# Attention and a mixture of experts in one kernel: row maxima 20 steps ahead instead of 40, twelve weight buffers, written-out loops and a shared last stage

## The chip, the cores and the metric

The kernel runs on one core of a Trainium2 chip. The metric is the time of one launch on the device in microseconds (us). The engines are TensorE (PE, with its weight loads as PEld), VectorE (DVE), ScalarE (ACT), GpSimd (POOL) and SyncE (SP); each works through its own instructions in order and waits on semaphores for the others. SP issues the plain DMAs, POOL the indirect ones.

## What is computed

```python
def _L0_attn_ref(x, WQ, bQ, ...):                     # x: (2, 2048, 256), 16 heads of 16
    scores = jnp.einsum('bhqd,bhkd->bhqk', q, k) / jnp.sqrt(jnp.float32(D_K))
    scores = scores + rel_bias.transpose(2, 0, 1)[None]          # relative positions, clipped at 511
    scores = jnp.where(causal[None, None], scores, -jnp.inf)
    out = jnp.einsum('bhqk,bhkd->bhqd', jax.nn.softmax(scores, axis=-1), v)
    return out.transpose(0, 2, 1, 3).reshape(b, t, d) @ WO.T + bO

def _L0_ffn_ref(x, Wr, W1, b1, W2, b2):               # 48 experts of 4 slices, 128 tokens each
    vals, idx = jax.lax.top_k((xf @ Wr.T).T, cap)
    w = jax.nn.softmax(vals, axis=-1)
    h = jax.nn.gelu(jnp.einsum('ecd,esdm->ecsm', xf[idx], W1) + b1[:, None], approximate=False)
    y = (jnp.einsum('ecsm,esmk->ecsk', h, W2) + b2[:, None]).reshape(E, cap, D) * w[..., None]
    return jnp.zeros_like(xf).at[idx.reshape(-1)].add(y.reshape(-1, D))

x = _layernorm(x + _L0_attn_ref(x, ...)); x = _layernorm(x + _L0_ffn_ref(x, ...))
```

The 4096 tokens are two sequences of 2048. All is float32 at the outside.

## The kernel before

Six stages follow one another.

**Projection** (to about 132 us). Q, K and V of all tokens are made and written to DRAM, Q and K split into bf16 parts.

**Attention.** The 32 heads are worked in 8 groups of 4 (`GROUPS`, `HG`). A group has 40 steps: query blocks `qb` 0 to 3 of 512 rows, and for each of them 4, 8, 12 or 16 key tiles `kt` of 128 (`SCORE_STEPS`, `GROUP_STEPS`). The last four steps of a block are on the diagonal and get narrower: 512, 384, 256, 128 queries. In a step TensorE makes the scores of 4 heads (L1188), adds the bias near the diagonal with small matmuls (L1202), ScalarE takes the exponentials of two halves (L690), and one step later TensorE multiplies them with the values (L1238).

The exponentials need each row's maximum first. It is found in a pass of its own: TensorE makes the scores once more with the queries as rows (`max_scores`, L1227), and VectorE reduces them, with the bias of `bq_sb` added where it matters (L860) and without (L864). A step's maxima have the widths of the same step's scores. When a block is done, VectorE negates the maxima (L870), POOL splits them into three bf16 parts (`split_max`, L577 to L584), TensorE turns them (`turn_max`, L1244), VectorE copies them (L877), and SP writes them to DRAM and reads them back as three more rows of Q (`max_rows`, L410 and L413). The scores of the block wait for this (`mrow_loaded`). The maxima of group g+1 are made beside the scores of group g, step for step, so the first group's maxima stand alone in a lead of 40 steps, and group 7 has none beside it. The rows of a block are turned in the first step of the next block, the output of a block (`turn_output`, `normalise`) in the second. Maxima, turned rows and turned outputs share three PSUM banks in a ring (`ring_places`, `ring_bank`). Groups 1 to 6 are a loop of three turns with two groups each on TensorE, VectorE and ScalarE; SP has its own loop of two turns, and POOL loops over the blocks. `phase` is SP's order of one group: rows of maxima, attended blocks out, the biases and values of the next group, and, once the maxima of the own group are done (`negmax_done`), the 2 MB of `bq_sb` and the Q and K of the group after next.

**Output projection, first norm, router logits**, then **top-k** on VectorE alone (L982 to L989).

**Experts.** Weights are loaded into 4 buffers (`expert_load`: four transfers for W1 and one for W2, 256 KB each), the first four during attention, then each as soon as the expert that had the buffer is through (`yT_ready`). For expert e TensorE computes the hidden layer (`hidden`, L1388: 32 matmuls), turns the tokens of e+1 (`turn_tokens`, L1377), turns the outputs of e-2 (L1411) and multiplies the second layer of e-1 (`outputs`, L1402). ScalarE does the Gelu (L749), VectorE the copies and the gate (`scale_y`, L1060) into 2 buffers `y_sb`. POOL copies the indices, gathers tokens four experts ahead (L623) and adds the outputs into DRAM with an indirect DMA (`scatter`, L637); each scatter waits for the one before to land. In POOL's order the gather of e+4 stands just ahead of the scatter of e.

**Last stage.** Eight chunks of 512 tokens are loaded into 4 buffers, VectorE makes the statistics (L1092, L1095), ScalarE the roots (L759), VectorE the scaling (L1105), SP stores.

```python
def scale_y(e, n):                                   # L1054
    if not (isinstance(e, int) and e < 2):
        dve.wait_ge(s["scattered"], 16 * (e - 1))
```

Of the kernel before, what the change touches and what calls it, by code (L numbers as in the profile page):

```python
# [23 lines left out]
P = 128  # L24
# [28 lines left out]
WLOADS = S + 1  # L53
PAIR = 2 * P
PAIRS = T // PAIR
FBUF, FT = 4, 4
# [3 lines left out]
GROUP_STEPS = 40  # L60

# [24 lines left out]
def ring_places(first_rows, rows, first_out, out, has_max, shift):  # L86

    order = []
    for qb in range(NQB):
        for kt in range(4 * (qb + 1)):
            if has_max:
                order += [(qb, kt, h) for h in range(HG)]
            if kt == 0 and (rows if qb else first_rows):
                order.append(("rows", qb))
            if kt == 1 and (out if qb else first_out):
                order.append(("out", qb))
    return {key: ((r + shift) % 3, order[r - 3] if r >= 3 else 3 - r) for r, key in enumerate(order)}  # L100

BEFORE = ring_places(False, True, False, False, True, 0)
FIRST = ring_places(True, True, False, True, True, len(BEFORE))
STEADY = ring_places(True, True, True, True, True, 0)
LAST = ring_places(True, False, True, True, False, 0)
# [10 lines left out]
def moe_layer(nc, x, WQ, bQ, WK, bK, WV, bV, WO, bO, table, Wr, W1, b1, W2, b2, out):  # L117
    ctx = ExitStack()
    with ctx:
# [6 lines left out]
        def dram(name, shape, dt):  # L126
# [48 lines left out]
            w_loaded0 w_loaded1 w_loaded2 w_loaded3 idx_copied idx_kept gathered0 gathered1 gathered2 gathered3 small_copied  # L175
            xg_turned xg_copied h_ready gelu_done yT_ready yT_copied y2_ready y2_scaled scattered
            acc_loaded0 acc_loaded1 acc_loaded2 acc_loaded3 fin_bn fin_aggr fin_var fin_rstd fin_std fin_done fin_stored""".split()
# [15 lines left out]
        w_loaded = [s[f"w_loaded{n}"] for n in range(NBUF)]  # L193
        gathered = [s[f"gathered{n}"] for n in range(NBUF)]
        acc_loaded = [s[f"acc_loaded{n}"] for n in range(FBUF)]
# [23 lines left out]
        w1_sb = sb("w1_sb", [P, NBUF, S, DT, M], F32)  # L219
        w2_sb = sb("w2_sb", [P, NBUF, S, 2 * KO], F32)  # L220

        with ExitStack() as st:
# [7 lines left out]

            Q0 = sa("Q0", [P, HG, T], BF16)
# [9 lines left out]
            bk_sb = sa("bk_sb", [P, 2, 2, BKW], F16)  # L242
# [32 lines left out]
        idx_c = sc("idx_c", [P, NBUF, 1], U32)  # L275
# [8 lines left out]
        y_sb = sc("y_sb", [P, 2, D], F32)  # L284
        fin_in = sc("fin_in", [P, FBUF, FT, D], F32)
        fin_out = sc("fin_out", [P, FBUF, FT, D], F32)
        fstats = sc("fstats", [P, 2, FT, 6], F32)
        fmv = sc("fmv", [P, 2, FT, 2], F32)
        fvar = sc("fvar", [P, 2, FT], F32)
        fstd = sc("fstd", [P, 2, FT], F32)  # L290
        frstd = sc("frstd", [P, 2, FT], F32)
# [3 lines left out]
        def expert_load(sp, e, n):  # L295

            for sl in range(S):
                sp.dma_start(w1_sb[:, n, sl, :, :],
                             W1[bass.ds(e, 1), sl].rearrange("e (t p) m -> p (e t) m", p=P)).then_inc(w_loaded[n], 16)
            sp.dma_start(w2_sb[:, n, :, :],  # L300
                         W2[bass.ds(e, 1)].rearrange("e s (p j) k -> p (e s) (j k)", p=P)).then_inc(w_loaded[n], 16)

        @block.sync
        def _(sp):
# [34 lines left out]
            def load_bias_k(hg, p):  # L339

                for side in range(2):
                    for part in range(2):
                        sp.dma_start(bk_sb[64 * side + 32 * part:64 * side + 32 * part + 32, p, :, :],
# [79 lines left out]
            def phase(g, hg, p):  # L423
# [5 lines left out]
                for qb in range(NQB):  # L429
                    if qb == 0:  # L430
                        max_rows(g, p, NQB - 1)
                        if has_before:
                            store_att(g - 1, hg - 1 + p, 1 - p, NQB - 1)
                            if has_next:

                                sp.wait_ge(s["pv_done"], GROUP_STEPS * g)
                                load_bias_k(next_hg, 1 - p)
                                load_values(next_hg, 1 - p)
# [1018 lines left out]
```

## Time and profile before

| | |
|---|---|
| median of 3 runs | 1703.63 us (1703.35 to 1707.6) |
| the profiled execution | 1704.93 us, its span 1703.1 us |
| PE busy | 1431.1 us, 84% of the span |
| DVE, ACT, POOL busy | 1096.2, 742.0, 241.1 us |
| granted TensorE clock, mean | 0.908 of full speed |
| DMA | 200.55 MB, mean 118 GB/s |

Busy time is the union of an engine's instructions. Matmuls are pipelined, so a busy PE can still be waited for by nobody or be slower than it could be. The granted clock has two levels, 1.2 and 2.4 GHz, shown as 0.50 and 1.00; a stretch that has both stands in between. In a row of the time line, the bracket names what ended the idle time before it.

### The profile page before, as it was taken

The numbers are of one execution on the slowest core, as the hardware profiler recorded it, in microseconds if no ns is written. First come the engines' busy times: TensorE is split into PE (matmuls) and PEld (weight loads), VectorE is DVE, ScalarE is ACT, GpSimd is POOL, SyncE is SP. The second block draws the span as 40 slices with busy tenths as digits, with TensorE's granted clock in tenths as the row PEclk, the third lists the DMA queues.
The fourth block names the chain that finished last, engine by engine and source line by source line (L and its number), as shares of the span: only waits on it lengthen the run. The fifth ranks groups of instructions, "written<-read, shape, count | busy, mean of one in ns | idle before, by whom it ended". The sixth has DMA issues, their size and how long they took to land.

```text
span 1703.1 us, 36927 instructions
## 1 busy us (share of the span) xinstructions
PE 1431.1 (84%) x12032; PEld 672.1 (39%) x12032; DVE 1096.2 (64%) x3118; ACT 742.0 (44%) x1186; POOL 241.1 (14%) x381
## 2 busy tenths in 40 slices
PE   6888999999999899999899999897900099998980
PEld 4451133333333233333333333223700098888870
DVE  5559978778788688778678778201789822222226
ACT  2440045555556455555456556574400044444430
POOL 3332000000000000000000000001300134444440
PEclk9995589999999999999999999998955599999995
DMA  6999500311312212303203200002630069899966
GB/s 211 338 350 280 190 6 5 117 54 46 91 43 73 66 39 74 95 9 91 78 9 91 80 5 5 8 8 72 216 111 0 7 197 255 253 260 255 258 162 203
DMA packets 199015, 200.55 MB, mean 118 GB/s; under 512 B 30320, under 2 KB 188016, under 8 KB 197776
## 3 DMA queue, kind: packets, MB, share of 16 engines
q1 hardware_dynamic: 189648, 186.01, 35.5%
q0 software_dynamic: 9216, 12.59, 4.0%
q8 instruction: 88, 1.44, 0.4%
q14 instruction: 63, 0.52, 0.1%
HBM read 145.56 MB, written 57.14 MB: 119 GB/s over the span
## 4 chain that ended last, share of the span: by engine, by line
PE 52%; DMA 14%; DVE 14%; issue 10%; ACT 6%; POOL 2%; POOLq 0%; SPq 0%; DVEq 0%; ACTq 0%
PE banks L1188 14%; PE banks L1227 14%; PE banks L1238 13%; DMA summed<-y_sb,idx_s 13%; ACT probs L690 5%; PE banks L1202 5%; DVE dump L860 4%; DVE top_i L985 2%; DVE top_v L982 2%; DVE logits L989 2%; POOL parts L569 2%; PE banks L1322 2%; PE banks L1388 2%; DVE mpart L864 1%; PE banks L1250 1%
## 5 line engine op out<-in xcount | busy, mean ns | idle before, releaser
L690 ACT ACTIVATE probs<-banks 128x1024 f32<-128x1024 f32 (+3 forms) x640 | 538.6, 893 | 501.9 <-PE banks L1202 408.7
L860 DVE CUSTOM_DVE_ANT_0 dump<-banks,bq_sb 128x512 f32<-128x512 f32 (+3 forms) x896 | 519.5, 630 | 114.7 <-PE banks L1227 113.4
L1227 PE MATMUL banks<-K,Q 96*128 96x512 bf16 (+3 forms) x1280 | 473.1, 378 | 16.5 <-issue 9.8
L1188 PE MATMUL banks<-Q,K 99*128 99x512 bf16 (+3 forms) x1280 | 402.9, 352 | 19.4 <-ACT probs L690 15.3
L1238 PE MATMUL banks<-probs,Vs 128*32 128x512 f32 (+3 forms) x2560 | 300.3, 541 | 0.2 <-ACT probs L690 0.2
L1227 PEld LDWEIGHTS banks<-K,Q 96*128 96x128 bf16 x1280 | 125.0, 98 | 361.0 <-DVE mpart L860 199.9
L864 DVE TENSOR_REDUCE mpart<-banks 128x1 f32<-128x512 f32 (+3 forms) x384 | 190.1, 551 | 68.0 <-PE banks L1227 67.0
L1388 PE MATMUL banks<-xgT,w_sb 128*128 128x128 f32 x1536 | 198.1, 289 | 1.2 <-DVE xgT L1041 1.2
L1388 PEld LDWEIGHTS banks<-xgT,w_sb 128*128 128x128 f32 x1536 | 189.0, 200 | 10.3 <-issue 10.3
L1188 PEld LDWEIGHTS banks<-Q,K 99*128 99x128 bf16 x1280 | 119.5, 98 | 183.4 <-ACT probs L690 122.5
L749 ACT ACTIVATE hid<-banks,b_c 128x128 f32<-128x128 f32 x384 | 108.4, 372 | 129.6 <-PE banks L1388 129.4
L1041 DVE COPY xgT<-banks 128x256 f32<-128x256 f32 x48 | 20.4, 425 | 188.3 <-PE banks L1377 188.3
L577 POOL CAST m_parts<-negm 128x16 bf16<-128x16 f32 x32 | 6.3, 198 | 897.7 <-DVE negm L870 897.7
L1202 PE MATMUL banks<-bk_sb,flip 64*32 64x512 f16 (+3 forms) x3584 | 105.4, 304 | 0.0
L1367 PE MATMUL banks<-ident,top_v 48*128 48x48 f32 x1 | 0.3, 339 | 115.7 <-DVE rev L1001 115.7
L637 POOL DMA_INDIRECT summed<-y_sb,idx_s x48 | 76.5, 1594 | 132.9 <-DMA summed<-y_sb,idx_s 106.3
L1238 PEld LDWEIGHTS banks<-probs,Vs 128*32 128x32 f32 x2560 | 50.4, 108 | 90.1 <-issue 82.3
L881 DVE COPY o_sb<-banks 128x512 f32<-128x512 f32 x32 | 22.0, 688 | 88.0 <-PE banks L1238 88.0
L860 DVE DVE_READ_ACCUMULATOR2_ANT mpart<- 128x1 f32 x896 | 73.8, 82 | 0.0
L1163 PE MATMUL banks<-xT,WT 128*128 128x512 f32 x128 | 61.1, 633 | 13.7 <-ACT xT L671 13.7
L1202 PEld LDWEIGHTS banks<-bk_sb,flip 64*32 64x32 f16 x3584 | 31.0, 89 | 64.1 <-issue 59.0
L1402 PE MATMUL banks<-hid,w_sb 128*64 128x128 f32 x768 | 55.7, 290 | 0.0
(131 smaller groups left out, 1043.4 us busy)
## 6 DMA issues: line engine op xcount, KB each, us to landing
w_sb<-L_ffn_W SPq DMA_DIRECT2D x240, 256.0 KB
bq_sb<-bias_wide SPq DMA_DIRECT2D x8, 2048.0 KB, 8.8
Q<-q_split SPq DMA_DIRECT2D x32, 384.0 KB, 3.7
K<-k_split SPq DMA_DIRECT2D x32, 384.0 KB, 4.6
v_groups<-v_st SPq DMA_DIRECT2D x8, 1024.0 KB, 5.9
Vs<-v_groups SPq DMA_DIRECT2D x8, 1024.0 KB, 5.3
q_split<-parts SPq DMA_DIRECT2D x16, 384.0 KB, 4.3
k_split<-parts SPq DMA_DIRECT2D x16, 384.0 KB, 3.5
```

The source lines that it names most:

```text
L637: nc.gpsimd.indirect_dma_start(out=acc_dram, out_offset=bass.IndirectOffsetOnAxis(ap=idx_s[:, n, :], axis=0), in_=y_sb[:, n % 2], in_offse ...
L690: nc.scalar.activation(probs[:, kt % 2, half, :, q0:QB], ps[:, 2 * half:2 * half + 2, q0:QB], ACT.Exp).then_inc(s["exp_done"], 1)
L749: nc.scalar.activation(hid[:, n % 2, j, :], ps[:, 2 + 2 * (n % 2) + j // 4, (j % 4) * P:(j % 4 + 1) * P], ACT.Gelu, bias=b1_c[:, n, j:j + ...
L860: V.tensor_tensor_reduce(out=dump[:, place, 0:width], in0=bank[:, 0:width], in1=bq_sb[:, p, h, col:col + width][:, ::-1], scale=1.0, scala ...
L864: V.reduce_max(dst, bank[:, 0:width], AX.X).then_inc(s["max_done"], 1)
L1163: last = mm(ps[:, 2 + j, :], lhsT=WT[:, j // 2, it, (j % 2) * P:(j % 2 + 1) * P], rhs=xT[:, u, it, :], start=it == 0, stop=it == DT - 1)
L1188: last = mm(ps[:, h, q0:QB], lhsT=Ks[p][0:ROWS + MROWS, h, kt * P:(kt + 1) * P], rhs=Qs[p][0:ROWS + MROWS, h, qb * QB + q0:(qb + 1) * QB], ...
L1202: last = mm(ps[k0:k0 + 32, h, q0:q0 + band], lhsT=flip[64 * (h % 2):64 * (h % 2) + 64, :], rhs=bk_sb[64 * (h % 2):64 * (h % 2) + 64, p, h ...
L1227: mm(ring_bank(g - 1, (qb, kt, h))[:, 0:(hi - lo) * P], lhsT=Qs[p][0:ROWS, h, i * P:(i + 1) * P], rhs=Ks[p][0:ROWS, h, lo * P:hi * P], sta ...
L1238: last = mm(ps[32 * h:32 * h + 32, 6, q0:QB], lhsT=Vs[:, p, kt, h, :], rhs=probs[:, kt % 2, h // 2, h % 2, q0:QB], start=kt == 0, stop=kt ...
L1388: last = mm(ps[:, 2 + 2 * (n % 2) + m // 4, (m % 4) * P:(m % 4 + 1) * P], lhsT=w1_sb[:, n, sl, it, :].rearrange("p (c j) -> p c j", j=2)[: ...
L1402: last = mm(ps[64 * side:64 * side + 64, 1, h * P:(h + 1) * P], lhsT=w2_sb[:, n, sl, j * KO:(j + 1) * KO], rhs=hid[:, n % 2, 2 * sl + j, : ...
```

## The change

- **Attention.** `AHEAD = 20`: in step t of group g the maxima of step t+20 are made, which is the second half of the same group (t under 20) or the first half of the next (t from 20 on). The lead has 20 steps. `ROWS_AT` and `OUT_AT` list in which step rows and outputs of which block are turned. `phase` has a new order, and its load of `bq_sb` stands ahead of the rows of block 3.
- **Loops.** The loops of attention and experts on all engines are written out.
- **Experts.** 12 weight buffers: 3 filled during attention, 9 after the first norm; then a load at each expert's end, with the delay of `LATER = 8` spread over the stage. W1 comes as one transfer of 1 MB, with rows of 2 KB (partition p holds rows 2p and 2p+1), and the tokens are turned with stride 2 to match. Four `y_sb` buffers, gathers six experts ahead, index copies on VectorE instead of POOL.
- **Last stage.** One buffer for each chunk, normalised in place, with rows of 4 KB to a partition; ScalarE scales (`Identity` with a scale and a bias), VectorE only half of the last chunk.

```diff
-WLOADS = S + 1
+WBUF, LOW = 12, 3
+LATER = 8
+GAHEAD = 6
+NIDX = 8
+WLOADS = 2
+AHEAD = 20
+ROWS_AT = {5: (0, 2), 21: (0, 3), 25: (1, 0), 33: (1, 1)}
+OUT_AT = {1: (-1, 3), 5: (0, 0), 13: (0, 1), 25: (0, 2)}
...
         def expert_load(sp, e, n):
-            for sl in range(S):
-                sp.dma_start(w1_sb[:, n, sl, :, :],
-                             W1[bass.ds(e, 1), sl].rearrange("e (t p) m -> p (e t) m", p=P)).then_inc(w_loaded[n], 16)
...
+            sp.dma_start(w1_of[n][:, :, :, :], W1[e:e + 1].rearrange("e s (p t) m -> p (e s) t m", p=P)
+                         ).then_inc(w_loaded[n], 16)
...
# phase(g, hg, p) of SP, as it is now
+                if has_before:
+                    store_att(g - 1, hg - 1 + p, 1 - p, NQB - 1)
+                    if has_next:
+                        sp.wait_ge(s["pv_done"], GROUP_STEPS * g)
+                        load_bias_k(next_hg, 1 - p)
+                        load_values(next_hg, 1 - p)
+                max_rows(g, p, 2)
+                store_att(g, hg, p, 0)
+                store_att(g, hg, p, 1)
                 if has_two_on:
                     sp.wait_ge(s["negmax_done"], NQB * g + NQB)
                     load_bias_q(hg + 1, p)
+                max_rows(g, p, 3)
+                if has_next:
+                    max_rows(g + 1, 1 - p, 0)
+                store_att(g, hg, p, 2)
+                for c in range(4):
+                    if c == 2 and has_next:
+                        max_rows(g + 1, 1 - p, 1)
+                    if has_two_on:
                         sp.wait_ge(s["s_ready"], 2 * (GROUP_STEPS * g + SCORE_STEPS[3] + 4 * c + 4))
                         load_chunk(hg + 1, p, c)
...
             sp.dma_start(acc_dram[:, :], x1_dram[:, :]).then_inc(s["acc_copied"], 16)
+            for e in range(LOW, WBUF):
+                expert_load(sp, e, e)
...
-            with sp.Fori(0, E // NBUF - 1) as i:
-                for n in range(NBUF):
-                    sp.wait_ge(s["yT_ready"], NBUF * i + n + 1)
-                    expert_load(sp, NBUF * i + NBUF + n, n)
+            for k in range(E - WBUF):
+                sp.wait_ge(s["yT_ready"], k + 1 + LATER * k // (E - WBUF - 1))
+                expert_load(sp, WBUF + k, k % WBUF)
...
-            def scatter(e, n, more):
-                nc.gpsimd.tensor_copy(idx_s[:, n, :], idx[:, bass.ds(e, 1)]).then_inc(s["idx_kept"], 1)
+            def scatter(e, w, more):
                 if more:
-                    hold(pool, s["xg_turned"], e + 1, s["pool_passed"])
-                    gather(e + NBUF, n)
-                hold(pool, s["idx_kept"], e + 1, s["pool_passed"])
+                    hold(pool, s["xg_turned"], e + GAHEAD - NBUF + 1, s["pool_passed"])
+                    gather(e + GAHEAD, w + GAHEAD)
                 hold(pool, s["y2_scaled"], e + 1, s["pool_passed"])
                 hold(pool, s["scattered"], 16 * e, s["pool_passed"])
...
# scale_y(e, n) of VectorE
-                if not (isinstance(e, int) and e < 2):
-                    dve.wait_ge(s["scattered"], 16 * (e - 1))
-                V.tensor_scalar(y_sb[:, n % 2], ps[:, 6 + n % 2, 0:D], gate_c[:, n], None, ALU.mult
+                if not (isinstance(e, int) and e < NBUF):
+                    dve.wait_ge(s["scattered"], 16 * (e - NBUF + 1))
+                V.tensor_copy(idx_s[:, n, :], idx[:, bass.ds(e, 1)])
+                V.tensor_scalar(y_sb[:, n], ps[:, 6 + n % 2, 0:D], gate_c[:, n], None, ALU.mult
                                 ).then_inc(s["y2_scaled"], 1)
...
# last stage, ScalarE
+            def fin_norm(c, pieces):
+                act.wait_ge(s["fin_shift"], c + 1)
+                for v in pieces:
+                    last = nc.scalar.activation(fin[:, c, v], fin[:, c, v], ACT.Identity, bias=fshift[:, c, v:v + 1],
+                                                scale=frstd[:, c, v:v + 1])
+                last.then_inc(s["fin_done"], 1)
...
# TensorE's order of a group
+            def group_pe(g, p):
+                for t in body_steps(g):
+                    qb, kt = unit_of_step(t)
+                    dg, m_qb, m_kt = max_step(t)
...
+                    if with_scores and kt == 0:
+                        pe.wait_ge(mrow_loaded[qb], 16 * g + 16)
...
-            with pe.Fori(0, 3) as i:
-                schedule((1 + 2 * i, 1))
-                schedule((2 + 2 * i, 0))
-            schedule((7, 1))
+            for i in range(3):
+                group_pe(1 + 2 * i, 1)
+                group_pe(2 + 2 * i, 0)
+            group_pe(7, 1)
```

## Rows read from the trace of the kernel before

**Rows 1.** Busy time by stretch: length, then each engine's busy us, clock, DMA share, GB/s.

```profile
176.20:218.85 42.65, 41.43 (x82) 8.43 (x82) 42.49 (x116) 0.00 (x0) 0.83 (x4) 0.50 0.50 158
218.85:1075.80 856.95, 828.51 (x7765) 275.08 (x7763) 666.46 (x2042) 471.55 (x561) 24.16 (x116) 0.99 0.19 53
1075.80:1171.40 95.60, 85.94 (x932) 21.34 (x924) 5.62 (x13) 67.04 (x80) 0.00 (x0) 1.00 0.03 7
1362.20:1650.15 287.95, 265.18 (x2424) 245.53 (x2425) 76.50 (x322) 121.54 (x388) 130.35 (x180) 0.97 0.87 242
1668.54:1703.10 34.56, 0.00 (x0) 0.00 (x0) 26.43 (x112) 1.64 (x8) 0.00 (x0) 0.50 0.75 243
```

**Rows 2.** VectorE in order of time, in the lead: start, us, engine, line.

```profile
176.13 0.69 DVE L864 TENSOR_REDUCE mpart<-banks 128x1 f32<-128x512 f32 x1
```

**Rows 3.** ScalarE in order of time: exponentials at starts of groups and of steps 20, 24.

```profile
461.90 1.02 ACT L690 ACTIVATE probs<-banks 128x1024 f32<-128x1024 f32 x1 [2.67 <-PE banks L1202]
...
588.66 1.02 ACT L690 ACTIVATE probs<-banks 128x1024 f32<-128x1024 f32 x1 [9.22 <-PE banks L1202]
...
708.94 1.02 ACT L690 ACTIVATE probs<-banks 128x1024 f32<-128x1024 f32 x1 [2.67 <-PE banks L1202]
...
956.42 1.02 ACT L690 ACTIVATE probs<-banks 128x1024 f32<-128x1024 f32 x1 [2.67 <-PE banks L1202]
...
1018.22 1.02 ACT L690 ACTIVATE probs<-banks 128x1024 f32<-128x1024 f32 x1 [1.51 <-PE banks L1202]
...
1027.31 1.02 ACT L690 ACTIVATE probs<-banks 128x1024 f32<-128x1024 f32 x1 [0.91 <-PE banks L1188]
...
1075.78 1.02 ACT L690 ACTIVATE probs<-banks 128x1024 f32<-128x1024 f32 x1 [1.83 <-PE banks L1202]
...
1126.39 1.02 ACT L690 ACTIVATE probs<-banks 128x1024 f32<-128x1024 f32 x1 [1.07 <-PE banks L1202]
```

**Rows 4.** The chain of waits over the whole span: start, us, what.

```profile
579.33 4.80 issue
```

**Rows 5.** SP's queue in order of time, in the lead.

```profile
161.74 1.92 SPq L410 DMA_DIRECT2D row_max<-m_rows  x1
175.09 0.74 SPq L413 DMA_DIRECT2D Q<-row_max  x1
```

**Rows 6.** DMA issues by name: count, KB each, median us to landing.

```profile
bq_sb<-bias_wide SPq DMA_DIRECT2D x8, 2048.0 KB, 8.8
...
attended<-att SPq DMA_DIRECT2D x32, 128.0 KB, 1.9
...
result<-fin_out SPq DMA_DIRECT2D x8, 512.0 KB, 3.1
...
summed<-y_sb,idx_s POOLq DMA_INDIRECT x48, 5.2
```

**Rows 7.** The chain of waits in the last experts and behind them.

```profile
1644.79 3.97 PE banks L1388 x32
...
1650.22 3.97 PE banks L1388 x32
...
1660.29 3.75 DMA summed<-y_sb,idx_s
...
1664.80 3.72 DMA summed<-y_sb,idx_s
...
1668.54 3.99 DMA fin_in<-summed
```

**Rows 8.** TensorE's waits from 1362 to 1655: us in total, times, longest.

```profile
PE banks L1377 <- DMA xg<-normed,idx_c: 22.2, 14, 2.6
```

**Rows 9.** VectorE in order of time, in the last stage: the scaling of two chunks.

```profile
1690.03 1.38 DVE L1105 TENSOR_SCALAR fin_out<-fin_in,fmv,frstd 128x256 f32<-128x256 f32 x4
...
1693.45 1.38 DVE L1105 TENSOR_SCALAR fin_out<-fin_in,fmv,frstd 128x256 f32<-128x256 f32 x4
```

**Rows 10.** ScalarE's groups from 1171 to 1240, the first norm: busy us, mean ns.

```profile
L716 ACT ACT_TABLE_LOAD x1 | 1.3, 1283 | 0.0
```

More of the change, by code:

```diff
@@ L83, in max_chunk, with unit_of_step, max_step, has_max @@
     return (kt % 4, kt // 4) if kt < 4 * qb else (4 * qb + 3 - kt, qb)
-def ring_places(first_rows, rows, first_out, out, has_max, shift):
-    order = []
[L92 to L99, printed above, removed]
+def unit_of_step(t):
+    qb = max(q for q in range(NQB) if SCORE_STEPS[q] <= t)
+    return qb, t - SCORE_STEPS[qb]
+def max_step(t):
+    return ((t + AHEAD) // GROUP_STEPS,) + unit_of_step((t + AHEAD) % GROUP_STEPS)
+def has_max(g, t):
+    return not isinstance(g, int) or 0 <= g + max_step(t)[0] < GROUPS
+def has_rows(g, t):
+    return t in ROWS_AT and (not isinstance(g, int) or 0 <= g + ROWS_AT[t][0] < GROUPS)
+def has_out(g, t):
+    return t in OUT_AT and (not isinstance(g, int) or g + OUT_AT[t][0] >= 0)
+def body_steps(g):
+    return range(GROUP_STEPS - AHEAD if isinstance(g, int) and g < 0 else 0, GROUP_STEPS)
+def ring_places(g, shift):
+    order = []
+    for t in body_steps(g):
+        if has_max(g, t):
+            order += [(t, h) for h in range(HG)]
+        if has_rows(g, t):
+            order.append(("rows", t))
+        if g != -1 and has_out(g, t):
+            order.append(("out", t))
     return {key: ((r + shift) % 3, order[r - 3] if r >= 3 else 3 - r) for r, key in enumerate(order)}
[L103 to L106, printed above, removed]
+BEFORE = ring_places(-1, 0)
+FIRST = ring_places(0, len(BEFORE))
+STEADY = ring_places(1, 0)
+LAST = ring_places(GROUPS - 1, 0)
 assert (len(BEFORE) + len(FIRST)) % 3 == 0 and len(STEADY) % 3 == 0
@@ L599, in _ @@
                 split_max(unit)
-            with pool.Fori(NQB, NQB * GROUPS) as unit:
+            for unit in range(NQB, NQB * GROUPS):
                 split_max(unit)
@@ L936, in _ @@
+            group_dve(-1, 1)
+            group_dve(0, 0)
+            for i in range(3):
+                group_dve(1 + 2 * i, 1)
+                group_dve(2 + 2 * i, 0)
+            group_dve(7, 1)
             take_output(7, 3)
@@ L1075, in _ @@
             turn_tokens(0, 0)
[L1076 to L1082 removed]
+            for w in range(NIDX):
+                step(w, w, True)
+            for i in range(1, E // NIDX - 1):
+                for w in range(NIDX):
+                    step(NIDX * i + w, w, False)
+            for w in range(NIDX):
+                step(E - NIDX + w, w, True)
             scale_y(E - 2, NBUF - 2)
@@ L1112, in _ @@
                     fin_stats(c + 1)
-                fin_norm(c)
+                fin_scales(c)
+            c = CHUNKS - 1
+            for v in range(FT // 2, FT):
+                last = V.tensor_scalar(fin[:, c, v], fin[:, c, v], fmv[:, c, v, 0:1], frstd[:, c, v:v + 1],
+                                       ALU.subtract, ALU.mult)
+            last.then_inc(s["fin_done_v"], 1)
         @block.tensor
@@ L1412, in turn_outputs, with step @@
                 last.then_inc(s["y2_ready"], 1)
-            def step(e, n, static):
-                hidden(e, n)
+            def step(e, w, static, turn):
+                n = w % NBUF
+                hidden(e, w, turn)
                 if not (static and e + 1 >= E):
```

351 lines of the change are left out of this document (158 added, 193 removed).

## The prediction

> **What bounds the kernel now.** I read the busy time by stretch first, because the whole-span shares mix six stages. [Rows 1] hold the five stretches that the change touches. Ahead of them stands the rest of the lead, in which VectorE reduces row maxima alone. From 176.2 to 218.85 us VectorE is busy 42.49 of 42.65 us and TensorE runs at granted clock 0.50. Then come seven head groups (218.85 to 1075.8), where TensorE is busy 828.5 of 857.0 us. The eighth group has no maxima beside it: 95.6 us, with TensorE and ScalarE both partly idle. The experts take 288 us at DMA share 0.87, and the last stage 34.6 us at DMA share 0.75 with VectorE busy 26.4. The output projection, the first norm and the top-k (1171.4 to 1362.2) are edited hardly at all.
>
> Second, VectorE in order of time through the lead [rows 2]: the reductions for step 20 start at 176.13, where today's lead is half done; it ends at 218.85.
>
> Third, ScalarE's first exponential of each group, as a clock of the group loop [rows 3]. Group 2 takes 588.66 - 461.90 = 126.76 us and group 3 takes 708.94 - 588.66 = 120.28. At the end of groups 2 and 4 the loop of groups 1 to 6 jumps back, and the chain of waits has 4.80 us of "issue" there [rows 4], with no engine or transfer to wait for. So one jump back costs about 6.5 us, with the clock's recovery in it.
>
> Fourth, the experts. In the quiet tail TensorE goes from one expert's hidden product to the next in 1650.22 - 1644.79 = 5.43 us [rows 7]. Over the whole stretch it needs 287.95/47 = 6.13. TensorE's waits there are for gathered tokens (22.2 us, 14 times, [rows 8]); no wait for a weight buffer is among the waits the view names. The gather of expert e+4 stands on POOL behind the scatter of e-1, and each scatter waits for the landing of the one before. A scatter lands in 3.75 us in the quiet tail [rows 7] and in 5.2 us in the median [rows 6]. With 0.8 us between landing and next start (1664.80 - 1660.29 - 3.75) that chain turns over in 6.0 us: it, not TensorE, sets the 6.13.
>
> **The change, part by part.** The sum is against the profiled execution: 1704.93 us, of which 1703.1 are its span; the median of the runs is 1703.63, 1.3 lower.
>
> 1. Maxima 20 steps ahead in place of 40. The lead keeps steps 0 to 19 and loses everything from 176.2 to 218.85: **-42.6 us** [rows 1, 2]. The same maxima now stand beside the first 20 steps of group 7. Group 6 with maxima needs 1018.22 - 956.42 = 61.8 us for these steps, group 7 without 1126.39 - 1075.78 = 50.6 [rows 3]: **+11.2**.
>
> 2. The new pairing. Each group keeps its products, so TensorE's sum stays. Steps 8 to 11 and 36 to 39, which end in narrow scores, now carry full maxima, and VectorE needs about 2.5 us for such a step (42.5 us for 20 steps whose widths add up to 17 full ones, [rows 1]). Steps 16 to 19 and 28 to 31 carry narrow maxima beside full scores. The first costs up to 1 us in the narrowest step, the second gives back most of it. Bounds: -1 to +3 us a group; I take +0.85, so **+7** for eight groups, near the low end because VectorE is idle 22% of the groups' time.
>
> 3. The row maxima of query block 3. They were ready 24 steps ahead; now they are finished in step 19, turned in step 21 and needed at step 24. Between lie TensorE's steps 20 to 23: 1027.3 - 1018.2, about 9 us, plus near 1 us because the narrow last maxima are done before the step's values. On SP's queue the 2 MB load of bq_sb is now issued just ahead of their store. Two small DMAs in a row (at most 1.9 us each, as the attended store, [rows 6]) would be in time. Behind bq_sb (8.8 us) they are not: in the lead a store issued at 161.74 behind such a load let SP go on only at 175.09 [rows 5]. So the row arrives some 8.9 + 0.2 + 1.9 = 11 us after the wait opens, against 10 to 10.6 us of cover: 0.5 us, in the six groups 0 to 5 that load bq_sb. Bounds 0 and 4 us each; **+3**. Block 2's rows (turned in step 5, needed at 12) and the next group's have 7 steps or more. Queued behind this wait on TensorE is all of block 3.
>
> 4. Written-out loops. Two jumps back go: **-13** (2 x 6.5, [rows 3, 4]). For the experts' loop I count nothing: its excess over 5.43 is put down to the gathers above. ScalarE's table load at each turn of its expert loop goes too; TensorE's other work covers it, and I count nothing. Lower bound of the part -15, upper 0 if straight code has to be waited for too.
>
> 5. Experts. Four y_sb buffers, gathers six ahead and no index copies on POOL take TensorE out of the scatter chain's reach for two more experts. 36 loads stand in the stage rather than 44, with 9 done in the top-k, whose stretch has room. 2 KB rows in W1 save some transfer time. Does the chain fall below 5.43? It needs a landing within 4.6 us. Bounds: 3.75 (quiet) and today's 5.2. A load starts at every expert's end, and a scatter that slips behind that burst finds quiet engines; with slack in the buffers nothing pulls it back into the burst. So I take TensorE as the bound: 47 x 5.43 = 255, and 2 for the start at the low clock, 257 in place of 288: **-31**. The tail after the last expert: **-1**, as fewer scatters are in arrears. The two more tiny copies per expert on VectorE lie in its idle time (76.5 of 288 us busy before, at DMA-bound pace); if VectorE were full they would cost 0.3 us each.
>
> 6. Last stage. VectorE's chunk takes 1693.45 - 1690.03 = 3.42 us, of which the scaling is 1.38 [rows 9]. That moves to ScalarE, so 2.05 us a chunk plus one small product: 8 x 2.1 = 17, after 4.0 us for the first load [rows 7], 1 for the last scaling and 3.1 for the last store [rows 6]: 25. The 8.4 MB of loads and stores at 243/0.75 = 324 GB/s [rows 1] need 26. I take 26.5 against 34.6: **-8**; bounds 0 (the transfers bind, 0.75 busy as now) and -11. ScalarE's Sqrt and Identity alternate; a reload of the function table each time would cost 1.28 us, and up to 16 reloads 20 us. The first norm's loop alternates eight Sqrt with Copies under a single load [rows 10], so I count none.
>
> The Trainium skill (ScalarE: Activation LUTs, Table sets) says that cheap functions, identity among them, are in every set, by which no reload comes; no run here shows Identity yet. By the page the sum stays as it is.
>
> Sum: -42.6 + 11.2 + 7 + 3 - 13 - 31 - 1 - 8 = -74.4, so 1630.5 on the profiled execution's scale and **1629** on the median's.
>
> **Rivals.** A: the scatter chain stays the bound. For it: [rows 6] show 5.2 us to landing, and loads per unit of time fall only from 1.31 MB in 6.13 us to 0.82 x 1.31 MB in 5.43, that is by 7%. Also W1 comes as one 1 MB transfer with rows of twice the length, so a scatter may stand behind longer pieces. Against: the slack named above. At today's 6.0 us the experts take 282 to 288, so 25 to 31 of the gain go: 1654 to 1660. If the excess over the quiet landing doubled (3.75 + 2 x 1.45 + 0.8 = 7.4 in bursts, near 6.6 in the mean), 55 go: 1684.
>
 By that rule the doubled case is the one to expect in a burst. The trace shows only that landings spread from 3.75 up, which is in its favour.
>
> B: the rows of block 3 come late by 3 to 5 us in every group, since the store now waits for bq_sb. The place is TensorE's wait at step 24. For it: 161.74 to 175.09 in [rows 5]. It costs 6 x 3 to 6 x 5: 1645 to 1655.
>
> C, slower than before: written-out code is not fetched ahead, and the engines stall as they now do at a jump. The price is 4.8 us a stall [rows 4]; it decides from 16 stalls on TensorE's path, which is two in each group. For it: the 4.8 us show that fetching takes time, and in the experts the DMA share is 0.87. Against: groups 0 and 7 and the first and last four experts are straight code already, and the chain holds a wait of this size in the groups only twice, here and once more two groups on, both at a jump. With 30 stalls: 1773.
>
> D: the change does less than it says in the experts, because weights were never what TensorE waited for [rows 8]. Then all rests on gathers and y_sb, as in A.
>
> **How the numbers follow.** Forecast case 0.62 (1618 to 1640), A 0.20 (0.16 at 1654 to 1660, 0.04 above), B 0.12, C 0.03, anything else 0.03. The range runs from 1614 (part 2 and 3 at zero, last stage at -11, chain quiet) to 1658, which takes in B and half of A. Runs of this kernel differ by some 0.3%, which is about what a measurement can tell from no change. Faster by more than that: 0.96; within it: 0.01; slower: 0.03.
>
> **What would show it.** Right: the first exponential near 180 us; no group above 123 us, no 4.8 us of "issue"; the last group 11 us longer than 95.6; TensorE steps of 5.43 us through the experts with hardly a wait for gathers; last stage 26 to 27 us. Wrong: an idle TensorE ahead of the first scores of block 3 (B); scatters landing in over 4.7 us with TensorE waiting for gathers or y_sb (A); table loads in the last stage; "issue" inside groups (C).

## The result, and the profile after

The kernel after takes **1657.12 us** (median of four runs, 1651.59 to 1660.98), the kernel before on the same chip 1705.62 (four runs, 1703.35 to 1708.39). The ratio is 0.9713, with a 95% interval of 0.9679 to 0.9746. The profiled execution of after took 1660.98 us, the slowest of the four; its span is 1659.2. The gain is 48.5 us between these medians and 43.9 us between the spans of the profiled executions; 75 were forecast. The time is inside the range by 0.9 us, at its upper end, where rival A had been put.

Busy time by stretch after: the lead, which now has 20 steps (the 42.65 us of the first row of [rows 1] are gone), groups 0 to 6, group 7, experts from the first hidden product to the last, tail to the last landing, last stage. Columns: stretch, length, busy us (times) of PE, PEld, DVE, ACT, POOL, then granted clock, DMA share, GB/s.

```profile
132.40:178.05 45.65, 43.77 (x103) 9.33 (x102) 44.78 (x166) 0.00 (x0) 8.57 (x9) 0.50 0.91 248
178.05:1022.94 844.89, 817.39 (x7752) 267.17 (x7744) 662.62 (x2041) 471.07 (x560) 23.18 (x112) 1.00 0.20 60
1022.94:1129.54 106.60, 100.07 (x1010) 28.94 (x1002) 48.05 (x126) 67.17 (x80) 1.66 (x8) 1.00 0.03 7
1322.14:1607.39 285.25, 265.88 (x2424) 247.30 (x2424) 80.48 (x409) 107.48 (x376) 111.79 (x88) 0.96 0.76 207
1607.39:1632.84 25.45, 7.12 (x72) 6.12 (x70) 3.47 (x12) 3.57 (x9) 8.54 (x6) 0.74 0.28 31
1632.84:1659.20 26.36, 0.00 (x0) 0.00 (x0) 16.87 (x90) 15.92 (x38) 0.00 (x0) 0.50 0.82 319
```

Against before: the last stage is 8.2 us shorter, group 7 10.9 longer, and TensorE's 47 experts take 285.25 us where they took 287.95. The row of the experts is where the forecast gain is missing. TensorE is busy 265.88 of 285.25 us there, so it has idle time, and the DMA share fell from 0.87 to 0.76, so the transfers as a whole are not the limit either.

ScalarE's first exponential of each group (groups 0, 3, 4 and 7), as in [rows 3]; the bracket is the idle time before it and what ended it:

```profile
178.05 1.02 ACT L722 ACTIVATE probs<-banks 128x1024 f32<-128x1024 f32 x1 [48.21 <-PE banks L1245]
...
541.02 1.02 ACT L722 ACTIVATE probs<-banks 128x1024 f32<-128x1024 f32 x1 [2.15 <-PE banks L1245]
661.37 1.02 ACT L722 ACTIVATE probs<-banks 128x1024 f32<-128x1024 f32 x1 [2.15 <-PE banks L1245]
1022.94 1.02 ACT L722 ACTIVATE probs<-banks 128x1024 f32<-128x1024 f32 x1 [2.15 <-PE banks L1245]
```

The first comes at 178.05; before, it came at 222.90:

```profile
222.90 1.03 ACT L690 ACTIVATE probs<-banks 128x1024 f32<-128x1024 f32 x1 [92.00 <-PE banks L1202]
```

Group 3 takes 661.37 - 541.02 = 120.35 us. No group has the 126.8 of a jump any more, but the ordinary group has not become shorter.

Two of the waits of the expert stage (engine, tile and line, what it waited for: us in total, times, longest), and the chain of waits through one stretch of it:

```profile
POOL summed L668 <- DMA summed<-y_sb,idx_s: 152.9, 43, 6.9
...
PE banks L1416 <- DMA xg<-normed,idx_c: 18.6, 8, 3.3
```

```profile
by line: DMA summed<-y_sb,idx_s 93.7%; DMA xg<-normed,idx_c 22.8%; issue 11.4%; PE banks L1416 1.8%; DVE y_sb L1097 1.4%; PE banks L1452 0.8%; DVE idx_c L1109 0.5%; POOLq L82 0.5%; DVE idx_s L1096 0.2%; DVEq L74 0.2%
...
1472.43 9.00 DMA summed<-y_sb,idx_s
...
1482.21 5.82 DMA summed<-y_sb,idx_s
...
1488.81 3.87 DMA summed<-y_sb,idx_s
...
1493.45 3.73 DMA summed<-y_sb,idx_s
```

43 of the 48 scatters start when the one before has landed, and not when their own y_sb is ready. Such a start is 0.77 us behind a landing (1482.21 - 1472.43 - 9.00 = 0.78). In these rows the landing takes 3.73 to 9.00 us. TensorE feels the chain through the gathers, which stand behind the scatters in POOL's order: it waits 18.6 us for gathered tokens. SP's queue shows what the long one ran beside:

```profile
1472.63 0.37 SPq L333 DMA_DIRECT2D w<-L_ffn_W  x1
1473.04 0.51 SPq L335 DMA_DIRECT2D w<-L_ffn_W  x1
1478.07 0.37 SPq L333 DMA_DIRECT2D w<-L_ffn_W  x1
1478.48 0.51 SPq L335 DMA_DIRECT2D w<-L_ffn_W  x1
1483.66 0.37 SPq L333 DMA_DIRECT2D w<-L_ffn_W  x1
```

L333 is the 1 MB load of W1. It starts 0.2 us behind the scatter that took 9.00 us, and a second one inside it; the scatter that took 5.82 meets the one at 1483.66; the two that took 3.87 and 3.73 meet none, as SP's next load comes only at 1500.63 (the waits of `LATER` leave such gaps). The mean landing of all 48 is 5.36 us (5.19 before), the longest 9.00 (6.84 before). With 0.77 between, the scatter chain takes 6.13 us an expert, and this is the rate of the stage.

### The profile page after: what moved, and what is told of

The parts are those of the page before. It is cut to its first block, busy times and chain, and to the rows that moved or that the text cites. A ratio compares the mean times of both kernels' runs of the same rounds, so it can differ in the third digit from the quotient of the medians.

```text
span 1659.2 us, 31106 instructions
## 1 busy us (share of the span) xinstructions
PE 1395.0 (84%) x12032; PEld 665.9 (40%) x12032; DVE 1090.0 (66%) x3192; ACT 743.2 (45%) x1205; POOL 223.8 (13%) x285
## 4 chain that ended last, share of the span: by engine, by line
PE 48%; DMA 16%; DVE 16%; issue 9%; ACT 8%; POOL 3%; POOLq 0%; SPq 0%; DVEq 0%; ACTq 0%
DMA summed<-y_sb,idx_s 15%; PE banks L1273 13%; PE banks L1284 13%; PE banks L1231 12%; ACT probs L722 7%; DVE dump L906 6%; PE banks L1245 5%; DVE top_i L1018 2%; DVE top_v L1015 2%; DVE logits L1022 2%; POOL parts L603 2%; DVE mpart L910 2%; PE banks L1361 1%; PE banks L1296 1%; ACT fin L796 1%
## 5 line engine op out<-in xcount | busy, mean ns | idle before, releaser
L1273 PE MATMUL banks<-K,Q 96*128 96x512 bf16 (+3 forms) x1280 | 456.0, 364 | 15.1 <-DVE v_st L878 3.8
L1428 PE MATMUL banks<-xgT,w 128*128 128x128 f32 x1536 | 198.7, 289 | 1.2 <-DVE xgT L1077 1.2
L1428 PEld LDWEIGHTS banks<-xgT,w 128*128 128x128 f32 x1536 | 189.6, 201 | 10.3 <-issue 10.3
L1245 PE MATMUL banks<-bk,flip 64*32 64x512 f16 (+3 forms) x3584 | 105.0, 303 | 0.0
L1245 PEld LDWEIGHTS banks<-bk,flip 64*32 64x32 f16 x3584 | 31.0, 89 | 67.4 <-issue 65.0
L1443 PE MATMUL banks<-hid,w 128*64 128x128 f32 x768 | 55.7, 290 | 0.0
```

What stands on the lines that cost most here:

```text
L1245: last = mm(ps[k0:k0 + 32, h, q0:q0 + band], lhsT=flip[64 * (h % 2):64 * (h % 2) + 64, :], rhs=bk_of[p][64 * (h % 2):64 * (h % 2) + 64, h ...
L1273: mm(ring_bank(g, (t, h))[:, 0:(hi - lo) * P], lhsT=Qs[p][0:ROWS, h, i * P:(i + 1) * P], rhs=Ks[p][0:ROWS, h, lo * P:hi * P], start=True, ...
L1428: last = mm(ps[:, 2 + 2 * (n % 2) + m // 4, (m % 4) * P:(m % 4 + 1) * P], lhsT=w1_of[w][:, sl, it, :].rearrange("p (c j) -> p c j", j=2)[: ...
L1443: last = mm(ps[64 * side:64 * side + 64, 1, h * P:(h + 1) * P], lhsT=w2_of[w][:, sl, j * KO:(j + 1) * KO], rhs=hid[:, n % 2, 2 * sl + j, : ...
```

## The experiments

Medians of all runs, the ratio to the runs of before on the same chip, and the stage as the profile has it: TensorE's time from the first hidden product to that of expert 47, the tail to the last landing, and the mean and longest landing of a scatter. Four sets of runs were made, each on one chip with before beside it: before and after; no loads to two sums; quarters paced to loops written out; the second run of after with the last three rows.

| kernel | median us (range) | ratio to before, 95% | experts + tail | landing, longest |
|---|---|---|---|---|
| before | 1705.62 | 1 | 287.95 + 18.4 | 5.19, 6.84 |
| after | 1657.12 (1651.59 to 1660.98) | 0.9713, 0.9679 to 0.9746 | 285.25 + 25.45 | 5.36, 9.00 |
| after, second chip run | 1662.28 (1655.14 to 1664.05) | 0.9736, 0.9704 to 0.9768 | 278.38 + 25.66 | 5.22, 9.05 |
| no loads in the stage | 1627.20 (1623.97 to 1630.27) | 0.9546, 0.9521 to 0.9571 | 256.21 + 18.01 | 3.85, 4.28 |
| W1 in quarters, 1 KB rows | 1646.64 (1641.69 to 1649.37) | 0.9672, 0.9647 to 0.9697 | 260.87 + 27.58 | 4.89, 7.10 |
| W1 in quarters, 2 KB rows | 1645.10 (1642.27 to 1646.07) | 0.9652, 0.9627 to 0.9678 | 269.61 + 26.80 | 5.05, 7.24 |
| two sums | 1635.53 (1633.24 to 1637.95) | 0.9604, 0.9577 to 0.9630 | 256.71 + 13.34 | 7.3, 10.3 |
| quarters, paced | 1645.27 (1644.47 to 1647.14) | 0.9651, 0.9622 to 0.9680 | 261.80 + 27.72 | 4.92, 6.76 |
| two y_sb | 1650.37 (1648.64 to 1653.17) | 0.9680, 0.9649 to 0.9710 | 275.31 + 24.56 | 5.13, 8.99 |
| four weight buffers | 1673.23 (1666.93 to 1683.01) | 0.9820, 0.9769 to 0.9871 | 290.80 + 27.93 | 5.52, 8.45 |
| before, loops written out | 1681.96 (1679.55 to 1688.26) | 0.9866, 0.9828 to 0.9905 | | 5.15, 6.46 |
| quarters, two y_sb | 1638.49 (1634.94 to 1645.28) | 0.9615, 0.9584 to 0.9646 | 261.51 + 24.33 | 4.83, 6.69 |
| scaling on VectorE | 1667.44 (1655.17 to 1670.98) | 0.9753, 0.9716 to 0.9790 | | 5.31, 8.92 |
| two sums, rows apart | 1629.61 (1626.10 to 1630.21) | 0.9546, 0.9517 to 0.9575 | 256.17 + 13.40 | 7.3, 9.6 |

**No loads in the expert stage.** The 36 loads are left out, and experts 12 to 47 compute with the weights of experts 0 to 11. The theory: scatters beside weight transfers land late, and their chain binds. The rival: the chain is long of itself, by POOL's issue, waits and gathers.

```diff
-            for k in range(E - WBUF):
-                sp.wait_ge(s["yT_ready"], k + 1 + LATER * k // (E - WBUF - 1))
-                expert_load(sp, WBUF + k, k % WBUF)
...
-                pe.wait_ge(w_loaded[w], WLOADS * 16 * turn + WLOADS * 16)
+                pe.wait_ge(w_loaded[w], WLOADS * 16)
```

> The changed kernel without the 36 weight loads that stand in the expert stage; experts 12 to 47 use the weights of experts 0 to 11 again, so the output is another. Theory (the chain of scatters stays the bound, because weight bursts lengthen a scatter's landing from 3.8 us to 5.5 in the mean): landings 3.7 to 4.0 us throughout, TensorE's step 5.43 us, first hidden product to last landing about 272 us instead of 310.7, the kernel near 1618. Rival (the chain is long of itself: POOL's issue, waits and gathers): landings over 4.6 us or gaps over 0.8 us remain, and the time stays within 10 us of 1657.

Its expert stage in the stretch view, and POOL in order of time:

```profile
1327.54:1583.75 256.21, 255.60 (x2424) 239.91 (x2424) 89.15 (x408) 107.48 (x376) 114.13 (x89) 0.99 0.30 48
```

```profile
1399.08 1.59 POOL L665 DMA_INDIRECT summed<-y_sb,idx_s  x1 [2.56 <-DVE y_sb L1094]
...
1404.52 1.59 POOL L665 DMA_INDIRECT summed<-y_sb,idx_s  x1 [2.56 <-DVE y_sb L1094]
```

TensorE is busy 255.60 of 256.21 us and takes 5.45 us an expert; a scatter lands in 3.85 us and now waits 2.56 us for its y_sb. With nothing else changed than the 36 loads, the stage has the length that the prediction gave it (255 + 2), and with the tail it takes 274.2 us, near the 272 expected here. The rival falls: the loads are the whole excess. The kernel came to 1627.20 where 1618 was expected; in its profile the first exponential stands at 182.03 and not at 178.05, in a lead that has the same code, and the groups take 1.2 us more, so over half of that miss lies ahead of the experts. TensorE was busy 10.3 us longer in the stage of after (265.88 against 255.60, with a granted clock of 0.96 against 0.99), beside its waits for gathers.

**What in the loads: rows, size or their burst.** After changed two things in the load of W1 at once: one transfer for four, and rows of 2 KB for 1 KB. Two kernels keep the 12 buffers and bring W1 in four transfers of 256 KB, the first with the rows of before, the second with those of after.

```diff
-            sp.dma_start(w1_of[n][:, :, :, :], W1[e:e + 1].rearrange("e s (p t) m -> p (e s) t m", p=P)
-                         ).then_inc(w_loaded[n], 16)
+            for sl in range(S):
+                sp.dma_start(w1_of[n][:, sl, :, :],
+                             W1[e:e + 1, sl].rearrange("e (t p) m -> p (e t) m", p=P)).then_inc(w_loaded[n], 16)
```

(The second has `"e (p t) m -> p (e t) m"` and keeps the stride of 2 in the turning of tokens; `WLOADS = 5` in both.)

> The changed kernel with W1 as before: four transfers of 256 KB with rows of 1 KB, tokens turned without stride. If rows of 2 KB or the single 1 MB transfer make a scatter wait longer in a burst, the mean landing falls from 5.36 to about 4.9 us and the expert stage shortens by 15 to 25 us (1632 to 1642). If only the amount of weight traffic matters, landings stay at 5.3 and the time is 1657 within 6 us, or a little more for the less efficient rows.

> The changed kernel with W1 in four transfers of 256 KB, rows of 2 KB as in the change. It parts the length of a row from the size of a transfer. If the row length is what holds a scatter up, this is as slow as the changed kernel (1657) and the run with 1 KB rows is faster; if the size of the transfer is, both runs with quarters are alike and faster (1632 to 1645); if neither, all three are at 1657 within 6 us.

Both gain, to 1646.64 and 1645.10, a little less than the 1632 to 1642 and 1632 to 1645 that were expected, and the longest landing falls from 9.00 to 7.10 and 7.24 us. In the profiles the 2 KB rows have the slower TensorE stage (269.61 against 260.87), in the medians they are 1.5 us ahead with intervals that overlap. So one transfer of 1 MB costs some 10 us against four of 256 KB (on different chips; the intervals of the two ratios just part), and an effect of the row's length is no larger than these runs can tell. By what path the one transfer holds a scatter up more wasn't found. The landings are still 4.9 and 5.1 us, which with 0.77 is more than 5.43: the chain still binds, if less.

A third kernel spreads the quarters over the expert: ahead of quarters 1 and 3 SP waits for the expert's next half of hidden products.

```diff
+                if m is not None and sl in (1, 3):
+                    sp.wait_ge(s["h_ready"], 2 * (m + 1) + (sl + 1) // 2)
```

> The run with W1 in quarters of 1 KB rows, and the quarters spread over TensorE's step: two at the expert's end, then one after half of the next hidden product, one and W2 after the whole. If a scatter is held up by the depth of the weight queue, an even flow makes it land in under 4.7 us and TensorE becomes the bound (mean landing 4.3 to 4.7, total 1628 to 1638). If it is held up by the share of the DMA time alone, it stays at 4.9 and 1646 within 5 us. If quarters now meet every scatter, it is slower than 1646.

1645.27, landing 4.92: the same as unpaced, though the four issues of an expert now span 3.9 us in the mean and not 1.7. That is the expected outcome for a delay by the share of DMA time alone; spreading the quarters over the expert brings nothing.

**Two sums.** The scatters go by turns into two sums in DRAM, each with a semaphore of its own, so that a scatter waits for the landing of the last but one (and so does the reuse of its `y_sb`). The second sum is zeroed beside the top-k, before the experts, and the last stage loads and adds both.

```diff
-                hold(pool, s["scattered"], 16 * e, s["pool_passed"])
+                done = (s["scattered"], scattered_odd)[w % 2]
+                hold(pool, done, 16 * (e // 2), s["pool_passed"])
...
+                V.tensor_tensor(fin[:, c], fin[:, c], fin_odd[:, c], ALU.add).then_inc(summed_up, 1)
```

> The changed kernel with two accumulators in DRAM: even experts add into one, odd ones into the other (zeroed during the top-k), so that a scatter waits for the one but last; the last stage loads both and VectorE adds them. Theory (the serial chain is the bound): the expert stage becomes TensorE-bound, first hidden product to last landing 268 to 278 us instead of 310.7, while the last stage grows from 26.4 to about 38 to 40 us for 4.2 MB more: 1628 to 1638 in all. Rival (the DMA engines or POOL are full): the stage stays over 295 us and the kernel is slower than 1657.

```profile
1324.22:1580.93 256.71, 256.10 (x2425) 240.41 (x2425) 88.69 (x409) 107.49 (x376) 114.12 (x89) 0.99 0.84 231
1594.27:1632.79 38.52, 0.00 (x0) 0.00 (x0) 26.77 (x98) 17.14 (x38) 0.00 (x0) 0.50 0.83 327
```

All loads are there (DMA share 0.84), scatters overlap and land in 7.3 us, and TensorE does not notice: 256.10 us busy of 256.71. Time (1628 to 1638), stage (268 to 278) and last stage (38 to 40) came as expected. This and the kernel without loads corner the cause from two sides: the loads may stay if the chain goes, and the chain may stay if the loads go. So the loads cost time through the landings in the chain, and in no other way that shows. The price stands in the second row, 38.5 us for the last stage instead of 26.4, as it loads a second sum at 327 GB/s.

**Buffers of y and of weights.**

```diff
-                if not (isinstance(e, int) and e < NBUF):
-                    dve.wait_ge(s["scattered"], 16 * (e - NBUF + 1))
+                if not (isinstance(e, int) and e < 2):
+                    dve.wait_ge(s["scattered"], 16 * (e - 1))
```

> The changed kernel with two buffers of scaled outputs again, gathers still six ahead. Theory: where the chain is the bound in the mean, more buffers only let TensorE run ahead of it and wait later, so the last scatter lands at the same time and the kernel is within 5 us of 1657. Rival (the slack was worth something): 10 us or more slower.

```diff
-WBUF, LOW = 12, 3
-LATER = 8
+WBUF, LOW = 4, 3
+LATER = 0
```

> The changed kernel with 4 weight buffers instead of 12: 44 loads stand in the expert stage instead of 36, one at each expert's end. Theory: each load makes the scatters beside it some 2 to 3 us longer, so 8 more cost 12 to 20 us: 1669 to 1677. If the buffers were worth nothing, 1657 within 5 us; if TensorE then waits for weights, over 1680.

Two y_sb in place of four: 1650.37, if anything faster (1657 within 5 was expected; the intervals of the two ratios overlap). With four, a scatter starts up to 19 us behind the start of the multiplication that fills its y_sb (mean 13.2); with two up to 10.3 (mean 6.2), and VectorE waits instead: 171.2 us in 44 waits for a landing, where it has none with four. The extra buffers hold results that wait for the same chain. Four weight buffers in place of twelve, and no `LATER`: 1673.23, slower by some 16 us, in the middle of what was expected, with landings of 5.52 and a tail of 27.93. So the early loads are worth what they take out of the stage.

**Quarters and two y_sb together**, on one chip with the kernel after again:

> The changed kernel with W1 in quarters of 1 KB rows and two buffers of scaled outputs. Each of the two alone was 7 to 11 us under the changed kernel, on other chips. If both act through the same thing (how often a load meets a scatter's data), they don't add: 1643 to 1650. If they are separate, 1636 to 1642.

> The changed kernel once more, on the chip of the three runs beside it, so that their differences of 10 us are read on one chip: 1657 within 4 us.

```profile
1320.74:1582.25 261.51, 258.21 (x2425) 240.06 (x2425) 78.88 (x407) 107.49 (x376) 112.58 (x88) 0.99 0.83 226
```

1638.49 against 1662.28 for after, 24 us less, and inside the 1636 to 1642 expected if the two gains add. The longest landing is 6.69 us and TensorE's step 261.51 / 47 = 5.56. The kernel after itself came out 5 us above its first median, just outside the 4 expected, with ratios of 0.9713 and 0.9736 on the two occasions and its expert stage at 310.7 and 304.0 us, so differences of under 5 us between kernels of different chip runs aren't read here.

**The kernel before with its attention loops written out.** `for i in range(3)` takes the place of the hardware loop on ScalarE, VectorE and TensorE, and `range(NQB, NQB * GROUPS)` that of POOL's; nothing else.

> The kernel before with only the attention loops of TensorE, VectorE, ScalarE and POOL written out. Forecast of part 4: the two waits of 4.8 and 5.0 us at the jumps back go, groups 2 and 4 take 120.3 us like the others, and the kernel gains 13 us (1690 against 1703.6). Rival (the fetch has to be waited for elsewhere): the gain is under 5 us and 'issue' shows inside the groups.

```profile
462.17 1.02 ACT L690 ACTIVATE probs<-banks 128x1024 f32<-128x1024 f32 x1 [2.38 <-PE banks L1202]
```

```profile
581.06 1.02 ACT L690 ACTIVATE probs<-banks 128x1024 f32<-128x1024 f32 x1 [2.38 <-PE banks L1202]
```

```profile
224.83:1055.95 831.12, 817.79 (x7748) 265.98 (x7740) 658.41 (x2032) 471.09 (x561) 23.18 (x112) 1.00 0.19 55
```

1681.96, a gain of 22.7 us on the 1704.70 of its chip where 13 were expected (the interval of the ratio makes it 16 to 29). A group takes 118.9 us (581.06 - 462.17): the jumps' 6.5 us are gone, and each group is also 1.4 shorter than the 120.28 of an unjumped group in [rows 3]. Groups 0 to 7 take 926.80 in place of 948.53, -21.7.

**Scaling on VectorE.** The last stage as it was before, in the new kernel:

```diff
+                for v in range(FT):
+                    last = V.tensor_scalar(fin[:, c, v], fin[:, c, v], fmv[:, c, v, 0:1], frstd[:, c, v:v + 1],
+                                           ALU.subtract, ALU.mult)
+                last.then_inc(s["fin_done"], 1)
```

> The changed kernel with the last stage's scaling on VectorE again; buffers, rows of 4 KB and the rest stay. Forecast of part 6: a chunk takes VectorE 3.4 us again, the stage goes from 26.4 to 34 to 36 us, so all of the 8 us gained come from the shared work. Rival: the 4 KB rows and free buffers made the gain, and the stage stays under 29 us.

```profile
1633.45:1666.91 33.46, 0.00 (x0) 0.00 (x0) 26.45 (x120) 1.64 (x8) 0.00 (x0) 0.50 0.65 251
```

33.46 us for the stage, a little under the 34 to 36 expected, and 26.36 with the work shared: 7.1 of the 8.2 us come from ScalarE's part, and about one is left for the in-place buffers and longer rows. The rival (under 29 us) falls. In the medians (1667.44 against 1662.28) the runs' own spread covers most of it.

**Two sums, rows apart.** In after, rows of maxima and outputs are turned in the same steps 5 and 25. Here they have steps of their own.

```diff
-ROWS_AT = {5: (0, 2), 21: (0, 3), 25: (1, 0), 33: (1, 1)}
+ROWS_AT = {7: (0, 2), 21: (0, 3), 29: (1, 0), 33: (1, 1)}
```

> Two accumulators as in the earlier run, and the rows of blocks 2 and 0 turned in steps 7 and 29 instead of 5 and 25, where an output is turned as well. The new pairing cost 13.8 us in groups 0 to 6 against the written-out loops of the other run, 0.6 us of it a group in step 5 and 0.9 in step 26. If the two turns in one step are the cause, groups take 119.3 to 119.8 us instead of 120.4 and the kernel 1625 to 1632; if VectorE's full maxima beside narrow scores are all of it, groups stay at 120.4 and the kernel at 1635.

```profile
182.13:1021.67 839.54, 815.86 (x7752) 268.13 (x7744) 661.32 (x2041) 471.03 (x560) 23.17 (x112) 1.00 0.21 60
```

1629.61, the fastest kernel here that does all its loads: 33 us below after on the same chip, and 0.9546 of before. Groups 0 to 6 take 839.54 us against 844.89, so the shared steps cost some 0.8 us a group: steps 5 and 26 are 0.6 us shorter each, steps 7 and 30 0.2 longer. That is 119.9 us a group, close to the 119.3 to 119.8 expected if the turns are the cause, and the kernel lies inside its 1625 to 1632.

## Why the prediction was right and wrong

The direction and the range held. The predicted time did not: it is 28 us off, mostly by one step. That the range held is in part luck: its upper end is 0.9 us above the median, and the second chip run of the same kernel, at 1662.28, lies beyond it.

**The step that failed** is that of part 5: "with slack in the buffers nothing pulls it back into the burst. So I take TensorE as the bound". It asked for a landing within 4.6 us and bounded it by 3.75 and 5.2, and then took the lower side by an argument on buffers. The landing came out at 5.36, above both bounds, so the chain takes 5.36 + 0.77 = 6.13 us an expert against TensorE's 5.43 to 5.45. Slack in front of a chain that is slower than its feeder does not speed it up; it only moves the wait. The scatters came to lag by up to 19 us behind their y_sb, TensorE waited 18.6 us for gathers, the sign that the prediction had named for A, and the lag is left over as the tail, 25.45 us in place of 18.4. Experts and tail together went from 306.3 to 310.7 where 32 us less were forecast, a miss of 36. Rival A named this mechanism and had a chance of 0.20. It had the better evidence: [rows 6] show 5.2 us, and the load on the transfers was to fall by 7% alone. Its time, 1654 to 1660, also came true, but partly by luck: it took 25 to 31 us from the gain for the chain, the chain took 36, and the loops gave back 8.7 that were not foreseen.

Its further case, a doubled excess, did not come in the mean. It came in places: 9.00 us is 5.2 above the quiet landing. Nor did the rows of 2 KB save transfer time, as part 5 had it: from 1400 to 1550 us the packets of the hardware queues took 55.3% of the engines' time for 26.06 MB, and 69.1% for 32.20 MB before, which is 1% less for each MB. The two kernels with quarters differ in row length (and the order of tokens that goes with it) and do not show it beyond their spread; one transfer in place of four does show.

**Part 1** was right: the first exponential came 44.85 us earlier (42.6), and group 7 took 10.9 longer (11.2). The first exponential stands between 178.05 and 182.13 in the other kernels with this lead, so the 2 us more say nothing.

**Part 2** was too small. Taking from groups 0 to 7 (948.53 to 951.49) the loops' -21.7, group 7's +10.9 and 1.7 for the late rows leaves +12.1 for the new pairing, against 7. Some 6 of them are the turning of rows and outputs in one step: all eight groups take 951.5 us in after and 945.75 with the rows apart. The forecast had put this at nothing. The other 6 are the pairing itself, near its 7, and the narrow steps cost what was said: step 11 (from the end of one pair of exponentials to the next) went from 1.58 to 2.15 us and step 39 from 1.42 to 2.15, under the 1 us a step that was allowed.

**Part 3** was right in place and near in size. In group 1 SP's queue, in order of time, has the load of bq_sb, the store of the maxima 6.9 us behind it and the load of the row another 3.0 us on; TensorE then starts again at 369.97, after 0.78 us idle:

```profile
357.77 0.37 SPq L387 DMA_DIRECT2D bq_sb<-bias_wide  x1
364.68 0.34 SPq L445 DMA_DIRECT2D row_max<-m_rows  x1
367.64 0.70 SPq L448 DMA_DIRECT2D Q<-row_max  x1
```

```profile
369.97 0.38 PE L1273 MATMUL banks<-K,Q 96*128 96x512 bf16 x1 [0.78 <-issue]
```

By ScalarE's time line step 24 took 3.68, 3.21 and 3.34 us in groups 1, 2 and 5 and 2.85 in groups 0, 3 and 4: 1.7 us in all, 3 forecast. Rival B (3 to 5 us in each of six groups) is refuted by this.

**Part 4** was too small: the two jumps' 13 us came, and 8.7 more, since every written-out group is 1.4 us shorter. Why an unjumped turn of the loop was that much longer wasn't tried. Rival C is refuted: in the groups of after TensorE has no idle time put down to "issue" above 0.78 us. The chain has one long "issue" behind the lead, 4.53 us at 1334.75, ahead of the first scatter; POOL's own row there says that it waited for y_sb of VectorE. Rival D, less than forecast in the experts, came true as far as it is A; but the twelve weight buffers were worth some 16 us, by the landings and not by waits for weights.

**Part 6** was right, 26.36 us against 26.5. VectorE's chunk is 2.07 us (1648.45 - 1646.38), with ScalarE's scaling beside it:

```profile
1646.38 1.40 DVE L1133 BATCH_NORM_STATS2 fstats<-fin 128x6 f32<-128x256 f32 x4
...
1648.45 1.40 DVE L1133 BATCH_NORM_STATS2 fstats<-fin 128x6 f32<-128x256 f32 x4
```

```profile
L796 ACT ACTIVATE fin<-fin,fshift,frstd 128x256 f32<-128x256 f32 x30 | 15.5, 588 | 0.1
...
L791 ACT ACTIVATE fstd<-fvar 128x4 f32<-128x4 f32 x8 | 1.5, 192 | 25.9 <-DVE fvar L1138 25.9
L791 ACT ACT_TABLE_LOAD x1 | 1.3, 1283 | 0.0
```

Eight Sqrt and thirty Identity alternate under a single load of 1.28 us, as the Trainium skill (ScalarE: Activation LUTs, Table sets) has it.

**Unforeseen:** the stretch from the last exponential to the first hidden product grew by 1.8 us. By ScalarE's first work on hidden values instead, that stretch is 195.9 us before and 196.4 after, and between 195.0 and 197.1 in the other kernels, whose code there hardly differs: it isn't told apart from the runs' spread.

The account closes: -44.85 + 2.96 in the groups, +1.8 between, +4.4 in experts and tail, -8.2 at the end make -43.9, the difference of the two spans. Against the forecast sum of -74.4 that is 30.5 us short: 36.4 from experts and tail, 5.1 from the pairing and 1.8 between, less 8.7 from the loops, 2.3 from the lead and 1.8 from the smaller parts.

## What to carry to other kernels

Where a stage's rate is that of a serial chain (a landing, then the next start), compare landing plus gap with the step of the engine it feeds; as long as it is the longer, buffers only store the arrears, and what helps is to shorten a link or run two chains by turns. A transfer in such a chain pays for what runs beside it: adding the loads' sizes is not enough, and making one load out of four can cost more than it saves, as it did here. And write a long loop body out once alone on the old kernel, to see what the jump and the turns cost, before summing it with other parts.

## What the runs showed of the hardware

- An indirect scatter with addition (128 rows of 1 KB) lands in 3.85 us in the mean without weight loads beside it (3.7 to 4.3). Beside weight loads in 256 KB pieces the mean is 4.8 to 5.2 and the longest 6.5 to 7.2; beside loads with a 1 MB transfer the mean is 5.1 to 5.5 and the longest 8.5 to 9.1. Two in flight at a time, into two sums, take 7.3 each and still pass more experts per unit of time.
- A hardware loop with a body of two groups on three engines (and one over the blocks on POOL) cost more than its jump: 120.3 us a group inside a turn, 118.9 written out, with the same instructions on TensorE.
- No engine was seen to stall for code in the written-out groups and experts of after, and none in the experts of two sums at a DMA share of 0.84; at the two jumps of before TensorE stood for 4.80 and 4.96 us.
